# Expert weight bank built by transposing output-row weights on the TensorE, with the low halves taken on the VectorE

## The chip, the core and the metric

The kernel runs on one core of a Trainium2 chip. The metric is the time of one execution on the device in microseconds, given as the median of several runs. The core has a TensorE (PE) for matmuls, a VectorE (DVE), a ScalarE (ACT), a GpSimd (POOL) and a SyncE (SP), which here only issues transfers. Each engine works through its own list of instructions in order, and waits only where a semaphore tells it to. If an instruction waits, everything behind it on the same engine waits too.

## The reference, cut to what matters

Two parts follow each other. The first part conditions 2048 tokens of 256 numbers: layer norms with gains and shifts gathered by token, three small networks, and a two-layer network over the joined result. Its output `u` feeds a mixture of eight experts, of which every token takes the best two.

```
h1 = x @ W1[e].T + (x @ A1[e].T) @ B1[e].T + b1[e]        # W1: (8, 512, 256)
h3 = x @ W3[e].T + (x @ A3[e].T) @ B3[e].T + b3[e]        # W3: (8, 512, 256)
g  = silu(h1) * h3
y  = g @ W2[e].T + (g @ A2[e].T) @ B2[e].T + b2[e]        # W2: (8, 256, 512)
out = x + sum over the two chosen experts of gate * y
```

A and B are low-rank (LoRA) factors of rank 16. They can be added to the weight itself, since `x @ (W + B A).T` is the same sum.

## The kernel before

The kernel never computes the LoRA products token by token. It builds a **bank** of merged weights first: for each expert e the matrices W1, W3 and W2, transposed, with the LoRA product added, times 64. Each number is kept as two 16-bit halves: `w_hi` is the sum rounded to f16, `w_lo` is what the rounding left. An expert has six parts (h = 0 to 5) of 128 x 512 numbers: h 0 and 1 are W1, 2 and 3 are W3, 4 and 5 are W2. So there are 48 parts.

The bank is built while the first part of the reference runs. The tokens go through that part in eight **blocks** of 256 (b = 0 to 7), and block b carries the six parts of expert b between its own steps. The order of the work on each engine is written out by hand in `block_of`, once for each engine; blocks 2 and later run as hardware loops, and the last ones are written out because they no longer prepare norms for later blocks. For one part of the bank:

- SP loads a whole matrix, already transposed on the host (`W1T`, `W3T`, `W2T`), into `w_stage`.
- PE computes the LoRA product of a part into one PSUM bank, `ps_lora` (L1228 for h 0 to 3, L1233 for h 4 and 5). It waits until the DVE has read that bank's former content (`w_sum`).
- DVE's `merge` (L833) adds 64 times the staged weight and writes the f32 sum to `w_full` in SBUF, of which there are three.
- ACT's `high_part` (L591) casts `w_full` to `w_hi`.
- POOL's `low_part` (L426) subtracts `w_hi` from `w_full` and writes `w_lo`.

The block's own steps on PE are: the first layer for its first half of the hidden units (L1244 to L1250), then transposes of the normed tokens of block b+1 (L1206) and their gains (L1214), the first layer's second half, transposes of `u` of block b-1 (L1270), the gain of block b+1 that needs `prod_t` (L1214), the second layer (L1262) and the logits of block b-1 (L1278). A part of the bank stands between any two of these. ACT's order in a block is: part 0, copies of PE's transposes (L596, L599), part 1, `xhat` (L570), `u_high` (L612), `hidden` (L606: the activation after the first layer, which waits for all of the first layer of the block), part 2, copy of `u`'s transposes (L617), parts 3 and 4, `hhat` (L577), part 5. DVE's is: second layer's result (L775) and its statistics, merge 0, centring (L792), merge 1, `shift_x` (L729), `finish_u` (L802), `scale_h` (L736 to L741), merge 2, products (L762, L764), merge 3, product (L770), merge 4, logits (L807 to L813), merge 5, expert indices (L819 to L825).

After block 7 the DVE works out the routing (L963 and on), and then 39 tiles of 128 token slots run through their experts, with matmuls of the two-half bank (L1414, L1430). That last stage needs the whole bank.

## Time and profile before

| | us |
|---|---|
| median of 3 runs | 411.98 (406.89 to 412.58) |
| profiled execution, its own time | 407.43 |
| its span, first to last instruction | 405.7 |
| the eight blocks with their preparation, up to the routing | about 0 to 203 |
| expert tiles | about 216 to 405.7 |

The profiled execution is one run of the program; the rows below are all from it. "us busy" of an engine is the sum of its instructions; "idle before" is the time for which the engine waited just ahead of an instruction, with the instruction that released it. The granted clock of PE is given as a share of 2.4 GHz: 1.00 is the upper level and 0.50 is 1.2 GHz; a stretch with a value between had both.

### The profile page before, as it was taken

How to read it: one execution, taken by the hardware profiler on the slowest of the kernel's cores; microseconds unless marked ns; L12 is line 12 of the kernel's file. 1: busy time of each engine (PE TensorE's matmuls, PEld its weight loads, DVE VectorE, ACT ScalarE, POOL GpSimd, SP SyncE). 2: the span in 40 equal slices, each digit the busy share in tenths (PEclk: the TensorE clock that was granted, in tenths of full speed). 3: DMA queues.
4: the chain of work that ended last, by engine and by line, in shares of the span. 5: the costliest groups of instructions: out<-in, count | busy, mean ns of one | idle time of the engine just before them, and what ended most of it. 6: DMA issues, size and time to landing. Idle time of an engine off the chain costs nothing.

```text
span 405.7 us, 7245 instructions
## 1 busy us (share of the span) xinstructions
PE 333.2 (82%) x1854; PEld 222.3 (55%) x1855; DVE 280.0 (69%) x637; ACT 145.7 (36%) x267; POOL 226.4 (56%) x232
## 2 busy tenths in 40 slices
PE   0274878998888898997348999999999999999980
PEld 0153465675655565765225566656666666666650
DVE  2587375977878787689983767666666766666650
ACT  1341024544444435443310343334334333433430
POOL 5067345786666665665505057666655657566542
PEclk9978777998989869999556999999999999999996
DMA  7981796973544433479205145544554554465432
GB/s 192 383 312 38 237 343 210 378 233 113 144 120 137 130 117 111 141 239 397 86 0 118 41 66 90 93 90 78 90 94 88 81 100 91 80 100 85 72 41 26
DMA packets 43534, 56.66 MB, mean 140 GB/s; under 512 B 24218, under 2 KB 36266, under 8 KB 42730
## 3 DMA queue, kind: packets, MB, share of 16 engines
q1 hardware_dynamic: 34076, 40.16, 32.6%
q0 software_dynamic: 8768, 14.42, 18.5%
q10 hardware_dynamic: 672, 1.87, 1.4%
q8 instruction: 7, 0.11, 0.1%
q14 instruction: 11, 0.09, 0.1%
HBM read 42.13 MB, written 12.12 MB: 134 GB/s over the span
## 4 chain that ended last, share of the span: by engine, by line
PE 50%; DVE 16%; issue 14%; DMA 6%; POOL 5%; ACT 2%; POOLq 2%; DVEq 1%; ACTq 0%
PE bank L1414 20%; PE bank L1430 9%; PE bank L1250 5%; PE bank L1262 4%; PE bank L1422 3%; DMA w_lo<-in_lora 3%; PE bank L1244 2%; DVE region L802 2%; POOL region L412 2%; POOLq L516 2%; POOL region L510 2%; PE bank L1278 1%; DVE region L736 1%; DVE region L738 1%; DVE region L833 1%
## 5 line engine op out<-in xcount | busy, mean ns | idle before, releaser
L1414 PE MATMUL bank<-w_hi,region 128*128 x312 | 100.5, 384 | 3.0 <-issue 1.6
L529 POOL DMA_INDIRECT out_rows<-region x39 | 61.8, 1584 | 64.3 <-ACT region L685 53.6
L426 POOL TENSOR_TENSOR w_lo<-region,w_hi 128x512 f16<-128x512 f32 (+1 forms) x48 | 55.6, 1166 | 19.2 <-ACT w_hi L591 18.8
L510 POOL DMA_INDIRECT region<-u_rows,region x39 | 45.7, 1173 | 26.9 <-issue 23.9
L1414 PE MATMUL bank<-w_lo,region 128*128 x156 | 59.9, 384 | 0.0
L1430 PE MATMUL bank<-w_hi,region 128*128 x312 | 57.5, 273 | 0.8 <-DVE region L1167 0.8
L591 ACT CAST w_hi<-region 128x512 f16<-128x512 f32 (+1 forms) x48 | 29.7, 619 | 64.3 <-DVE region L833 64.1
L1149 DVE SCALAR_TENSOR_TENSOR region<-bank,region 128x512 f32<-128x512 f32 x39 | 27.0, 691 | 36.4 <-PE bank L1414 35.9
L1414 PEld LDWEIGHTS bank<-w_hi,region 128*128 128x128 f16 x312 | 30.8, 99 | 38.2 <-issue 6.8
L1250 PE MATMUL bank<-region 128*128 128x256 f32 x192 | 50.0, 398 | 0.0
L673 ACT ACTIVATE region<-region 128x512 f32<-128x512 f32 x39 | 24.6, 631 | 58.8 <-DVE region L1149 58.8
L833 DVE SCALAR_TENSOR_TENSOR region<-region,bank 128x512 f32<-128x512 f32 x48 | 32.5, 677 | 16.8 <-PE bank L1233 11.4
L1430 PE MATMUL bank<-w_lo,region 128*128 x156 | 42.5, 273 | 0.0
L685 ACT ACTIVATE region<-region 128x256 f32<-128x256 f32 x39 | 19.8, 507 | 60.7 <-DVE region L1167 60.7
L1250 PEld LDWEIGHTS bank<-region 128*128 128x128 f32 x192 | 35.4, 198 | 9.6 <-issue 4.2
L1154 DVE SCALAR_TENSOR_TENSOR region<-bank,region 128x512 f32<-128x512 f32 x39 | 27.0, 691 | 17.4 <-PE bank L1414 16.6
L1430 PEld LDWEIGHTS bank<-w_hi,region 128*128 128x128 f16 x312 | 30.5, 98 | 4.2 <-issue 1.1
L1158 DVE TENSOR_TENSOR region<-region 128x512 f32<-128x512 f32 x39 | 27.0, 692 | 1.6 <-DVE region L1154 0.2
L1162 DVE TENSOR_TENSOR region<-bank,region 128x512 f16<-128x512 f32 x39 | 26.6, 682 | 1.1 <-ACT region L678 1.1
L410 POOL TENSOR_TENSOR region<-region 128x2 f32<-128x2 f32 x24 | 4.9, 206 | 37.5 <-DVE region L746 23.2
L678 ACT CAST region<-bank 128x512 f16<-128x512 f32 x39 | 22.6, 580 | 6.4 <-PE bank L1422 6.3
L1422 PE MATMUL bank<-ident,region 128*128 128x128 f32 x156 | 23.4, 273 | 0.6 <-DVE region L1162 0.6
(174 smaller groups left out, 530.1 us busy)
## 6 DMA issues: line engine op xcount, KB each, us to landing
region<-in_W1T SPq DMA_DIRECT2D x8, 512.0 KB, 3.6
region<-in_W3T SPq DMA_DIRECT2D x8, 512.0 KB, 4.1
region<-in_W2T SPq DMA_DIRECT2D x8, 512.0 KB, 4.4
region<-in_biases SPq DMA_DIRECT2D x1, 3840.0 KB, 15.3
u_rows<-region SPq DMA_DIRECT2D x8, 256.0 KB
region<-in_xT SPq DMA_DIRECT2D x1, 1536.0 KB, 12.7
region<-in_x SPq DMA_DIRECT2D x1, 1280.0 KB, 10.8
region<-in_biases SPq DMA_DIRECT2D x1, 1280.0 KB, 11.3
```

The costliest lines, as they stand in the source:

```text
L426: pool.tensor_tensor(w_lo[:, ds(e * WE + h * HALF, HALF)], w_full[h % 3], w_hi[:, ds(e * WE + h * HALF, HALF)], ALU.subtract).then_inc(S.w ...
L510: pool.indirect_dma_start(rows_in[i % RB], None, u_rows, bass.IndirectOffsetOnAxis(ap=slot_rows[:, 0, i:i + 1], axis=0)).then_inc((S.rows0 ...
L529: pool.indirect_dma_start(out, bass.IndirectOffsetOnAxis(ap=slot_rows[:, 1, i:i + 1], axis=0), y_gated[i % 2], None, compute_op=ALU.add).t ...
L591: act.copy(w_hi[:, ds(e * WE + h * HALF, HALF)], w_full[h % 3]).then_inc(S.w_hi, 1)
L833: dve.scalar_tensor_tensor(w_full[h % 3], w_stage[h // 2][:, (h % 2) * HALF:(h % 2 + 1) * HALF], WSCALE, ps_lora[:, :], mul, add).then_inc ...
L1149: dve.scalar_tensor_tensor(h1_sb[v], ps_h1[v][:, :], inv, biases[:, ds(at, H)], mul, add).then_inc(S.h1, 1)
L1154: dve.scalar_tensor_tensor(h3_sb[v], ps_h3[v][:, :], inv, biases[:, ds(at + H, H)], mul, add).then_inc(S.h3, 1)
L1158: dve.tensor_tensor(g_sb[v], h3_sb[v], silu_sb[v], mul).then_inc(S.g, 1)
L1250: last = pe.matmul(o, int_w1[:, w + n, hid], prod[:, n * BT:(n + 1) * BT], start=False, stop=(w == 0 and n == DC - 1))
L1414: last = pe.matmul(bank_[:, :], rowsT[q][:, (part_ + c) * P:(part_ + c + 1) * P], w_[:, ds(at + (w + c * H), H)], start=(n == 0), stop=(n ...
L1422: last = pe.transpose(ps_gT[:, n * P:(n + 1) * P], g_sb[v][:, n * P:(n + 1) * P], ident[:, :])
L1430: last = pe.matmul(ps_y[:, 0:D], g_[v][:, c * P:(c + 1) * P], w_[:, ds(at + (2 * DC * H + c * D), D)], start=(n == 0), stop=(n == len(pass ...
```

## The change

The weights now come by output row (`W1`, `W3`, `W2`, not transposed on the host). PE transposes them itself: ahead of each part's LoRA product it issues four 128 x 128 f32 transposes of `w_stage` against the identity into `ps_lora`, and the LoRA matmul then accumulates on top of them. ACT's `high_part` reads the sum from PSUM, times 64, and writes `w_hi`. DVE's `merge` reads the same PSUM bank, times 64, subtracts `w_hi` and writes `w_lo`. POOL's `low_part` and the buffers `w_full` are gone, and so are the two ACT instructions at the start that scaled the LoRA factors by 64 (L559). Waits change with this: PE's next part waits for `w_lo` (it waited for `w_sum`), DVE's merge waits for ACT's `w_hi` of the same part, ACT's `high_part` waits for PE itself, and SP's next load waits for PE.

```diff
@@ -303,8 +302,8 @@
 
             def load_weights(e, parts):
                 for p in parts:
-                    w = (a.W1T, a.W3T, a.W2T)[p]
-                    after(sp, S.w_sum, (e - 1) * HALVES + 2 * p + 2)
+                    w = (a.W1, a.W3, a.W2)[p]
+                    after(sp, S.lora_ps, (e - 1) * HALVES + 2 * p + 2)
                     sp.dma_start(w_stage[p], w[ds(e * P, P), :]).then_inc((S.w1s_in, S.w3s_in, S.w2s_in)[p], 16)
 
             def load_lora(e, columns, used):
...
@@ -420,12 +419,6 @@
             def rstd_c(b):
                 rstd(c_mv[:, :, 1], c_ve, c_rs, S.c_mv, (b + 1) * KB, S.c_ve, S.c_rstd, b + 1)
 
-            def low_part(e, h):
-                n = e * HALVES + h
-                pool.wait_ge(S.w_hi, n + 1)
-                pool.tensor_tensor(w_lo[:, ds(e * WE + h * HALF, HALF)], w_full[h % 3],
-                                   w_hi[:, ds(e * WE + h * HALF, HALF)], ALU.subtract).then_inc(S.w_lo, 1)
-
             def u_low(b):
                 pool.wait_ge(S.u_hi, b + 1)
                 pool.tensor_tensor(u_split[:, :, D:], u, u_split[:, :, 0:D], ALU.subtract).then_inc(S.u_lo, 1)
...
@@ -555,9 +536,6 @@
 
             act.dma_start(lora_f, a.lora).then_inc(S.lora_in, 16)
             act.wait_ge(S.lora_in, 16)
-            for n, columns in enumerate((LA13, LA2)):
-                act.activation(lora_f[:, columns], lora_f[:, columns], ACT.Copy, scale=WSCALE).then_inc(S.lora_scaled, 1)
-            act.wait_ge(S.lora_scaled, 2)
             for half in (slice(0, LORA // 2), slice(LORA // 2, LORA)):
                 act.copy(lora_h[:, half], lora_f[:, half]).then_inc(S.lora_hi, 1)
 
...
@@ -587,8 +565,8 @@
 
             def high_part(e, h):
                 n = e * HALVES + h
-                act.wait_ge(S.w_sum, n + 1)
-                act.copy(w_hi[:, ds(e * WE + h * HALF, HALF)], w_full[h % 3]).then_inc(S.w_hi, 1)
+                act.wait_ge(S.lora_ps, n + 1)
+                act.activation(w_hi[:, ds(e * WE + h * HALF, HALF)], ps_lora[:, :], ACT.Copy, scale=WSCALE).then_inc(S.w_hi, 1)
 
             def copy_T(b):
                 act.wait_ge(S.xT_ps, b + 1)
...
@@ -826,12 +804,9 @@
 
             def merge(e, h):
 
-                n = e * HALVES + h
-                dve.wait_ge(S.lora_ps, n + 1)
-                dve.wait_ge((S.w1s_in, S.w3s_in, S.w2s_in)[h // 2], (e + 1) * 16)
-                after(dve, S.w_lo, n - 2)
-                dve.scalar_tensor_tensor(w_full[h % 3], w_stage[h // 2][:, (h % 2) * HALF:(h % 2 + 1) * HALF],
-                                         WSCALE, ps_lora[:, :], mul, add).then_inc(S.w_sum, 1)
+                dve.wait_ge(S.w_hi, e * HALVES + h + 1)
+                dve.scalar_tensor_tensor(w_lo[:, ds(e * WE + h * HALF, HALF)], ps_lora[:, :], WSCALE,
+                                         w_hi[:, ds(e * WE + h * HALF, HALF)], mul, sub).then_inc(S.w_lo, 1)
 
             def split_table(kinds, n):
 
...
@@ -1222,16 +1197,22 @@
                     pe.wait_ge(S.lora_k0_in, 16 * 7)
                 elif h in (0, 4):
                     pe.wait_ge(S.lora_k13_in if h == 0 else S.lora_k2_in, 16 * e)
-                after(pe, S.w_sum, n)
+                if h % 2 == 0:
+                    pe.wait_ge((S.w1s_in, S.w3s_in, S.w2s_in)[h // 2], (e + 1) * 16)
+                after(pe, S.w_lo, n)
+                for t in range(HALF // P):
+                    row = t * D + (h % 2) * P if h < 4 else (t % 2) * H + ((h % 2) * 2 + t // 2) * P
+                    pe.matmul(ps_lora[:, t * P:(t + 1) * P], w_stage[h // 2][:, row:row + P], ident[:, :], is_transpose=True,
+                              start=(t == 0), stop=False, skip_group_check=True)
                 if h < 4:
                     a0, b0 = (h // 2) * D + (h % 2) * P, LB.start + (h // 2) * H
                     last = pe.matmul(ps_lora[:, :], lora_k[0:3 * R, a0:a0 + P], lora_k[0:3 * R, b0:b0 + H],
-                                     start=True, stop=True)
+                                     start=False, stop=True, skip_group_check=True)
                 else:
                     for c in range(2):
                         a0, b0 = LA2.start + ((h % 2) * 2 + c) * P, LB.start + 2 * H
                         last = pe.matmul(ps_lora[:, c * D:(c + 1) * D], lora_k[0:3 * R, a0:a0 + P],
-                                         lora_k[0:3 * R, b0:b0 + D], start=True, stop=True)
+                                         lora_k[0:3 * R, b0:b0 + D], start=False, stop=True, skip_group_check=True)
                 last.then_inc(S.lora_ps, 1)
 
             def layer1(b, c, between):
...
@@ -1497,8 +1478,7 @@
         "aw": f(i["aw"]),
         "int_W1": f(i["int_W1"]), "int_w2g": f(np.concatenate([i["int_W2"], i["Wg"].T], axis=1)),
         "norm_rows": f(np.concatenate([i["int_b2"], i["int_g"], i["int_be"]])),
-        "W1T": by_chunk(i["W1"].transpose(0, 2, 1)), "W3T": by_chunk(i["W3"].transpose(0, 2, 1)),
-        "W2T": by_chunk(i["W2"].transpose(0, 2, 1)),
+        "W1": by_chunk(i["W1"]), "W3": by_chunk(i["W3"]), "W2": by_chunk(i["W2"]),
         "lora": f(np.concatenate([er(i["A1"]), er(i["A3"]), er(i["B1"].transpose(0, 2, 1)),
                                   er(i["B3"].transpose(0, 2, 1)), er(i["B2"].transpose(0, 2, 1)),
                                   er(i["A2"])], axis=1)),
...
```

The order of the steps on each engine is otherwise as it was. The next rows show two places in block 1, as the engines' lists stand. First PE, from part 2 of the bank to the second layer, before the change (L1228 is the LoRA product, L1250 the first layer, L1270 the transposes of `u`, L1214 a gain, L1262 the second layer):

```order
L1228 MATMUL bank<-region 128x512 [waits w_sum]
L1250 MATMUL bank<-region 128x256 x4
L1270 MATMUL bank<-ident,region 128x128 [waits u]
L1270 MATMUL bank<-ident,region 128x128 x3
L1228 MATMUL bank<-region 128x512 [waits w_sum]
L1214 MATMUL bank<-region 128x256 [waits prod_t]
L1214 MATMUL bank<-region 128x256
L1262 MATMUL bank<-region 128x256 [waits c,zT]
```

The same place in the changed kernel (L1205 is the new transpose, L1209 the LoRA product, L1231 the first layer, L1251 the transposes of `u`, L1189 a gain, L1243 the second layer):

```order
L1205 MATMUL bank<-ident,region 128x128 [waits w_lo,w3s_in]
L1205 MATMUL bank<-ident,region 128x128 x3
L1209 MATMUL bank<-region 128x512
L1231 MATMUL bank<-region 128x256 x4
L1251 MATMUL bank<-ident,region 128x128 [waits u]
L1251 MATMUL bank<-ident,region 128x128 x3
L1205 MATMUL bank<-ident,region 128x128 [waits w_lo]
L1205 MATMUL bank<-ident,region 128x128 x3
L1209 MATMUL bank<-region 128x512
L1189 MATMUL bank<-region 128x256 [waits prod_t]
L1189 MATMUL bank<-region 128x256
L1243 MATMUL bank<-region 128x256 [waits c,zT]
```

Four transposes stand ahead of each LoRA product, and the first of them carries the wait for `w_lo`. Second, ACT in the same block, from `hidden` on, before the change (L606 is `hidden`, L591 a part's high half, L617 the copy of `u`'s transposes):

```order
L606 ACTIVATE region<-bank,region 128x256 [waits l2_ps,l1_ps]
L606 ACTIVATE region<-bank,region 128x256
L591 CAST w_hi<-region 128x512 [waits w_sum]
L617 COPY region<-bank 128x512 [waits uT_ps]
L591 CAST w_hi<-region 128x512 [waits w_sum] x2
```

And in the changed kernel (L584 is `hidden`, L569 a part's high half, L595 the copy):

```order
L584 ACTIVATE region<-bank,region 128x256 [waits l2_ps,l1_ps]
L584 ACTIVATE region<-bank,region 128x256
L569 ACTIVATE w_hi<-bank 128x512 [waits lora_ps]
L595 COPY region<-bank 128x512 [waits uT_ps]
L569 ACTIVATE w_hi<-bank 128x512 [waits lora_ps] x2
```

The high half of part 2 keeps its place behind `hidden`, and reads PSUM. Third, DVE's merge 2 in the same block, with its neighbours, first before (L741 statistics, L833 the merge, L746 moments) and then in the changed kernel (L719, L808, L724):

```order
L741 BN_STATS region<-region 128x6
L833 SCALAR_TENSOR_TENSOR region<-region,bank 128x512 [waits w_lo,w3s_in,lora_ps]
L746 BN_AGGR region<-region 128x2 [waits h_st]
```

```order
L719 BN_STATS region<-region 128x6
L808 SCALAR_TENSOR_TENSOR w_lo<-bank,w_hi 128x512 [waits w_hi]
L724 BN_AGGR region<-region 128x2 [waits h_st]
```

The merge stays where it was and waits for ACT in place of PE.

## Rows read from the trace of the kernel before

**Rows 1.** Stretches of blocks 1 to 6, and block 7 with routing; busy us per engine

```profile
core 0: us, PE busy (x) PEld busy (x) DVE busy (x) ACT busy (x) POOL busy (x), PEclk, DMA share, GB/s
68.36:83.93 15.57, 14.73 (x77) 10.61 (x76) 13.85 (x32) 8.56 (x17) 11.59 (x15) 1.00 0.85 299
83.93:102.41 18.48, 16.49 (x78) 11.56 (x77) 14.60 (x41) 8.68 (x18) 14.17 (x17) 0.91 0.53 172
102.41:122.25 19.84, 16.42 (x77) 11.42 (x77) 16.36 (x39) 8.71 (x17) 13.17 (x16) 0.91 0.46 130
122.25:142.64 20.39, 16.80 (x77) 11.74 (x76) 16.57 (x42) 8.97 (x18) 13.35 (x17) 0.89 0.43 127
142.64:161.81 19.17, 17.62 (x78) 12.21 (x77) 15.89 (x39) 8.33 (x16) 11.63 (x14) 0.85 0.37 109
161.81:176.63 14.82, 14.70 (x77) 10.61 (x77) 10.57 (x28) 7.36 (x15) 8.96 (x9) 1.00 0.47 132
176.63:202.97 26.34, 16.82 (x88) 12.37 (x87) 25.19 (x88) 8.68 (x15) 15.18 (x15) 0.81 0.68 265
```

**Rows 2.** Timeline of DVE in block 3: start, us, engine, line, operation, idle before

```profile
123.72 2.02 DVE L824 COPY top<-region 128x16 f32 x1 [0.16 <-DVE region L819]
130.58 1.11 DVE L729 SCALAR_TENSOR_TENSOR region<-region 128x2 f32<-128x2 f32 x1 [0.57 <-POOL region L412]
```

**Rows 3.** Lines L824, L729 and L802 on DVE: durations in ns, min/median/max

```profile
L824 DVE COPY top<-region x8: 159/221/2018, 85.1 to 202.2; 128x16 f32<-128x16 f32 x4, 128x16 f32 x4
L729 DVE SCALAR_TENSOR_TENSOR region<-region x8: 141/1106/3126, 18.0 to 150.8; 128x2 f32<-128x2 f32 x8
L802 DVE SCALAR_TENSOR_TENSOR region<-region x16: 471/473/1453, 75.0 to 194.8; 128x256 f32<-128x256 f32 x16
```

**Rows 4.** Timeline of POOL at the first of these moments

```profile
123.41 2.29 POOL L426 TENSOR_TENSOR w_lo<-region,w_hi 128x512 f32 x2
```

**Rows 5.** Timeline of PE in block 6, at the upper clock

```profile
166.41 1.09 PE L1206 MATMUL bank<-ident,region 128*128 128x128 f32 x8
167.34 0.60 PE L1214 MATMUL bank<-region 96*128 x4
170.03 1.99 PE L1250 MATMUL bank<-region 128*128 128x256 f32 x8
171.86 0.60 PE L1270 MATMUL bank<-ident,region 128*128 128x128 f32 x4
175.32 1.06 PE L1278 MATMUL bank<-region 128*128 128x8 f32 x8
```

**Rows 6.** Lines L833 (DVE), L591, L678, L606 (ACT): durations in ns

```profile
L833 DVE SCALAR_TENSOR_TENSOR region<-region,bank x48: 643/678/689, 49.6 to 195.4; 128x512 f32<-128x512 f32 x48
L591 ACT CAST w_hi<-region x48: 602/618/633, 50.3 to 197.0; 128x512 f16<-128x512 f32 x24, 128x512 f32 x24
L678 ACT CAST region<-bank x39: 566/585/586, 227.4 to 391.8; 128x512 f16<-128x512 f32 x39
L606 ACT ACTIVATE region<-bank,region x16: 466/470/475, 61.9 to 186.0; 128x256 f32<-128x256 f32 x16
```

**Rows 7.** Timeline of PE in block 2, where its clock falls, and in block 7

```profile
96.18 0.39 PE L1228 MATMUL bank<-region 48*128 48x512 f16 x1 [1.59 <-DVE region L833]
97.13 3.55 PE L1262 MATMUL bank<-region 128*128 128x256 f32 x8
186.77 1.99 PE L1262 MATMUL bank<-region 128*128 128x256 f32 x8
```

**Rows 8.** Timeline of ACT at the start and of ACT and DVE in block 0

```profile
16.21 1.15 ACT L559 ACTIVATE w_lo<-w_lo 128x512 f32<-128x512 f32 x2 [11.68 <-DMA w_lo<-in_lora]
61.12 0.73 ACT L629 ACTIVATE region<-bank,w_lo 128x4 f32<-128x4 f32 x4 [5.13 <-PE bank L1332]
61.66 0.69 DVE L833 SCALAR_TENSOR_TENSOR region<-region,bank 128x512 f32<-128x512 f32 x1 [1.98 <-PE bank L1228]
```

**Rows 9.** Timeline of DVE at the end of block 7

```profile
195.36 0.67 DVE L833 SCALAR_TENSOR_TENSOR region<-region,bank 128x512 f32<-128x512 f32 x1
```

17 lines of the change are left out of this document (2 added, 15 removed).

## The prediction

> **What bounds the kernel now.** I read the stretches by block first. Only the part up to about 203 us is touched; the expert stage behind it reads the same bank in the same order, so I carry its time over unchanged. Inside the touched part there are two kinds of block. In block 1 (68.36 to 83.93 us) and block 6 (161.81 to 176.63) PE is busy for 14.7 us of 15.57 and of 14.82: PE sets their length [rows 1]. Blocks 2 to 5 (83.93 to 161.81, 77.88 us, 19.5 each) are longer with the same steps on PE; there DVE is busy 14.6 to 16.6 us a block, and PE waits for its merges, as for 1.59 us ahead of part 3 in block 2 [rows 1, 7]. After block 7 DVE runs alone to the routing (25.2 us busy of 26.34) [rows 1].
>
> The timeline of DVE shows why it is so full in blocks 2 to 5. A copy of 128x16 takes 2.02 us and a 128x2 operation 1.11 us [rows 2], though the shortest of their kind take 0.16 and 0.14 us [rows 3]. The copy ends at 125.74, as a pair of POOL's `low_part` ends (123.41 to 125.70 [rows 4]), and the other comes right behind POOL's L412, where the next pair begins. `finish_u` (L802) has 0.47 us as its usual time and 1.45 as its longest [rows 3]. So POOL's work costs DVE about 1.86 + 0.97 + 0.98 = 3.8 us in such a block.
>
> **The change part by part.**
>
> *POOL's low halves go.* POOL was not the bound, so its 48 operations of 1.15 us (half of a pair's 2.29 [rows 4]) are worth nothing by themselves; what is given back is DVE's 3.8 us in each of blocks 2 to 5. That is worth something only until PE is the bound.
>
> *DVE.* Merge stays one 128x512 operation with one PSUM and one SBUF operand. The nearest rows are the old form itself, 0.64 to 0.69 us [rows 6]; I take 0.68. Zero net, and either end moves the round below by under 0.05 us.
>
> *ACT.* The high half now reads PSUM. The same conversion out of PSUM takes 0.585 us in the expert stage, against 0.618 out of SBUF [rows 6]: 0.03 us less, nothing.
>
> *PE.* It gains 4 transposes for each part, 24 in a block. Eight such transposes (L1206) start at 166.41 and the next group at 167.34: 0.93 / 8 = 0.116 us; I take 0.44 us for four [rows 5]. That is 6 x 0.44 = 2.6 us in a block: 14.7 becomes 17.3 us of PE work. At 1.2 GHz it would be 0.88 for four.
>
> Here a rule of the Trainium skill can be set against the row. "TensorE: Matmul & The Clock Gate", Part 4 (PE-mode transpose), gives about 275 ns for a 128x128 bf16 transpose in a kernel's context. By that, an estimate from the page, four would take 1.1 us and a block 4 us more than by my sum; the trace has 116 ns from start to start, so the row decides.
>
> *The waits.* This is the larger term. All six parts go through one PSUM bank. Before, the bank was free once DVE had read it, one step behind PE. Now PE -> ACT -> DVE must pass before the next four transposes may start: about 0.60 (high half) + 0.68 (low half) [rows 6] and 0.3 for three signals = 1.6 us after each LoRA product, if ACT and DVE are free. Between the products PE has other work, and I lay it beside the 1.6 us:
> - part 0 to 1: four matmuls of the first layer, 1.9 us [rows 5], cover it, unless DVE is still in its statistics ahead of merge 0: 0 to 0.4 us.
> - part 1 to 2: transposes, gains and half a layer, over 3 us: covered.
> - part 2 to 3: ACT's high half of part 2 stands behind `hidden`, which waits for the whole first layer. From the end of the product: 1.83 (rest of the layer, 170.03 to 171.86 [rows 5]) + 0.15 + 0.84 (`hidden`, two of 0.47 that overlap a little [rows 6]) + 0.60 + 0.10 + 0.68 + 0.06 = 4.2 us. PE has 1.83 + 0.5 of its own (L1270 [rows 5]). It waits 1.9 us. DVE is held at merge 2 too, with the products for the next block behind it.
> - part 3 to 4: gain and second layer, 2.1 us: covered.
> - part 4 to 5: the logits, 1.0 us (L1278 [rows 5]): PE waits 0.6 us.
> - part 5 to 0 of the next block: half a layer, 2 us: covered.
>
> So 2.5 to 2.9 us of waits, and a block of 17.3 + 2.8 = 20.1 us, with or without POOL's collisions. DVE's own work, at most 16.6 - 3.8 = 12.8 us, fits under that.
>
> *Block by block*, against the stretches of rows 1:
> - Start: ACT loses the two scalings, 1.15 us on the chain into the first norms [rows 8]. A little is lost again where PE waits for its own inputs: -1.0.
> - Block 0: `hidden` waits for the networks' bias (ACT L629 ends at 61.85 [rows 8]); merge 2 can end only at 61.85 + 0.84 + 0.6 + 0.1 + 0.68 = 64.1, and it ended at 62.35 [rows 8]. That is 1.75, then the transposes of parts 3, 4 and 5 (1.3) and about 0.5 more of wait at part 5: +3.5.
> - Block 1: 20.1 - 15.6 = +4.5.
> - Blocks 2 to 5: 4 x 20.1 - 77.9 = +2.5. The 3.8 us given back per block go here: into PE's transposes and its waits.
> - Block 6: 14.7 + 2.6 + 2.6 = 19.9, against 14.8: +5.1.
> - Block 7 and routing: PE reaches its second layer (186.77 [rows 7], 10.1 us after the block's start) three us later, by 4 x 0.44 and the wait at part 3. The last merge (195.36 [rows 9]) ran without waiting; now it needs ACT's high half, which stands behind ACT's last copies of `u`: the round of 1.6 us and what ACT is late, some 1.9. Together, less what POOL no longer takes, +4.6.
>
> Sum: -1.0 + 3.5 + 4.5 + 2.5 + 5.1 + 4.6 = +19.2 us with PE at its upper clock wherever it was there before or fell only for DVE.
>
> *PE's clock.* Behind a wait of 1.59 us in block 2 the granted clock fell, and the second layer took 3.55 us; in block 7 without such a wait it took 1.99 [rows 7]. That is 1.6 us a time. The clock's share is 0.85 to 0.91 in each of blocks 2 to 5, and 1.00 in blocks 1 and 6, where PE hardly waits [rows 1]. The wait at part 3 will be 1.9 us in each of blocks 1 to 6, at the same place ahead of the second layer, but PE has more work around it. Between no fall and six I take three: +4.8.
>
> Total +24: 407.4 + 24 = 431.4 us for an execution like the profiled one. The median before is 4.6 us above that execution, and the runs lie at both levels (406.89, 411.98, 412.58), so I put the forecast at **432 us**.
>
> **Rivals.**
>
> *The clock falls everywhere.* Six falls are 9.6 us: 407.4 + 19.2 + 9.6 = 436, with the median's level 441. For it: blocks 2 to 5, with a wait of this kind, all have a clock below 1.00 [rows 1]. Against: PE is fuller here. The same part of "TensorE: Matmul & The Clock Gate" says that transposes don't count as PE being busy in the same way; by that the new work would not hold the clock up, and this rival would be the case. In the rows the eight transposes of block 6 ran at 2.4 GHz, with matmuls around them, which doesn't decide it. Chance 0.22.
>
> *PE's own work alone decides, not slower.* If the round over ACT and DVE were hidden, above all at part 3, blocks would be 17.3 us: block 0 +1.5, block 1 +1.8, blocks 2 to 5 69.2 - 77.9 = -8.7, block 6 +2.6, the end +2.6, the start -1.0: -1.2 us, 406 to 411. It decides from the point where the wait at part 3 is under about 0.5 us. For it: DVE's collisions are real and worth 15 us over four blocks, and every clock fall of blocks 2 to 4 (1.6 us each) would go too. Against: ACT's list puts the high half behind `hidden`. Chance 0.12; a third of that is faster by over 2%.
>
> *The new operations are dearer than their rows.* f32 transposes that run like f32 matmuls (L1250: 1.99 us for eight passes of 256 columns [rows 5]) would take about 0.24 us each, +3 us in each of eight blocks: 455 us. Or the two readers of one PSUM bank disturb each other. Nothing in the trace speaks for it, since the existing transposes have the same operands. Chance 0.06.
>
> **How the numbers follow.** Forecast 0.60, with its own range of 423 (no falls and 1 us of waits covered per block) to 439; clock everywhere 0.22; not slower 0.12; dearer 0.06. The range for eight in ten is 420 to 443: it takes in the forecast and the first rival, and leaves out the last two. A measurement of this kernel can tell about 2% (8 us) from no change, so slower means over 420. Slower 0.87, within 2% 0.09, faster 0.04.
>
> **What would show it.** Right: blocks 1 to 6 all take about 20 us from start to start; DVE's small operations (the old L824, L729) are at 0.15 us; PE waits some 1.9 us for DVE ahead of part 3's transposes and 0.6 ahead of part 5's, in every block, and DVE waits for ACT at merge 2; four transposes take 0.44 us; the expert stage is as long as before. Wrong: blocks of 17 to 18 us (the waits are hidden), blocks 2 to 5 clearly shorter than 19.5, a merge or high half over 0.75 us, transposes over 0.15 us at the upper clock, or a different length of the expert stage.

## The result, and the profile after

The changed kernel takes **432.67 us** (median of 10 runs, 431.14 to 433.24), beside 407.05 us (400.96 to 414.83, 10 runs) for the kernel before on the same chip. The kernel before has runs at about 401, 407 and 412 us; the ratio compares the runs of each kernel that lie within 1.5% of its fastest, and is 1.072 (95% interval 1.066 to 1.078). The change made the kernel slower by 25.6 us by medians. The profiled run took 432.46 us, its span is 429.8 us against 405.7: +24.1 us.

The busy time of the engines over the whole span, from the page of the profile after:

```profile
PE 357.2 (83%) x2046; PEld 244.6 (57%) x2047; DVE 263.2 (61%) x637; ACT 142.9 (33%) x265; POOL 170.0 (40%) x184
```

DVE lost 16.8 us of busy time (280.0 before) and POOL 56.4 (226.4); PE gained 24.0 (333.2). ACT has nearly the same (142.9, and 145.7 before). So three engines have less or equal work, and only PE got busier. Part of that busy time is work done at the lower clock, as the stretches show.

The stretches of blocks 1 to 6, each from the first matmul of the block's first layer to the next, as in [rows 1], and the first 26.34 us of block 7 (start:end, length, busy us per engine, granted clock):

```profile
core 0: us, PE busy (x) PEld busy (x) DVE busy (x) ACT busy (x) POOL busy (x), PEclk, DMA share, GB/s
69.35:90.81 21.46, 19.33 (x101) 14.48 (x100) 13.25 (x33) 8.14 (x16) 6.00 (x10) 0.92 0.71 248
90.81:111.23 20.42, 17.84 (x101) 13.28 (x100) 13.72 (x39) 8.34 (x17) 6.53 (x10) 1.00 0.42 135
111.23:133.97 22.74, 19.61 (x102) 14.26 (x101) 13.82 (x39) 8.35 (x17) 6.53 (x10) 0.92 0.39 125
133.97:155.96 21.99, 19.41 (x101) 14.38 (x101) 13.95 (x39) 8.33 (x17) 6.16 (x10) 0.92 0.35 105
155.96:178.70 22.74, 19.65 (x101) 14.42 (x101) 13.82 (x39) 8.35 (x17) 4.41 (x7) 0.92 0.31 102
178.70:200.16 21.46, 19.33 (x102) 14.47 (x101) 10.10 (x27) 6.58 (x13) 2.10 (x3) 0.92 0.33 96
200.16:226.50 26.34, 19.81 (x112) 15.22 (x111) 16.98 (x69) 8.39 (x14) 5.45 (x7) 0.88 0.63 243
```

The last row is not the counterpart of the last one of [rows 1], it only has the same length: DVE's operation that ends the stretch there (L1062 at 202.97, here L1037) starts at 228.25, so block 7 with the routing takes 28.09 us where it took 26.34.

Against [rows 1] there is now one kind of block. Blocks 1 and 6, once 15.6 and 14.8 us, take 21.5; blocks 2 to 5, once 19.5 on average, take 22.0. Block 2 is the only one with the clock at 1.00 throughout, and at 20.42 us it is the clean price of a block. DVE is busy 13.7 to 14.0 us in blocks 2 to 5 and POOL 4.4 to 6.5: neither bounds anything by its sum.

PE's timeline around part 3 (the transposes are L1205, the LoRA products L1209 and L1214, the first layer L1225 and L1231, the second layer L1243, the logits L1259), with lines from blocks 1 to 5:

```profile
79.72 0.60 PE L1205 MATMUL bank<-ident,region 128*128 128x128 f32 x4
80.25 0.39 PE L1209 MATMUL bank<-region 48*128 48x512 f16 x1
84.70 0.66 PE L1205 MATMUL bank<-ident,region 128*128 128x128 f32 x4 [1.71 <-DVE w_lo L808]
...
104.92 0.66 PE L1205 MATMUL bank<-ident,region 128*128 128x128 f32 x4 [1.95 <-DVE w_lo L808]
106.05 1.89 PE L1243 MATMUL bank<-region 128*128 128x256 f32 x8
110.33 0.66 PE L1205 MATMUL bank<-ident,region 128*128 128x128 f32 x4 [0.63 <-DVE w_lo L808]
...
127.15 3.00 PE L1243 MATMUL bank<-region 128*128 128x256 f32 x8
129.94 1.06 PE L1205 MATMUL bank<-ident,region 128*128 128x128 f32 x4
...
131.36 1.06 PE L1259 MATMUL bank<-region 128*128 128x8 f32 x8
133.06 0.66 PE L1205 MATMUL bank<-ident,region 128*128 128x128 f32 x4 [0.64 <-DVE w_lo L808]
...
135.46 1.92 PE L1231 MATMUL bank<-region 128*128 128x256 f32 x4
...
171.83 3.30 PE L1243 MATMUL bank<-region 128*128 128x256 f32 x8
```

Three things are to be read there. The transposes of a part and the product behind them start 80.25 - 79.72 = 0.53 us apart. PE waits 1.7 us (blocks 1 and 6) or 1.95 us (blocks 2 to 5) for DVE's low half ahead of part 3, and 0.42 or 0.63 us ahead of part 5. And the second layer behind the long wait takes 1.89 us in some blocks and 3.00 or 3.30 in others; these are places at which the granted clock falls. In block 3 it is 0.50 from 128 to 131 us and back at 1.00 from 132 to 134 (the logits at 131.36 take 1.06 us and four transposes 0.66, as in block 2); then it is 0.50 a second time, from 135 to 138, at the start of block 4 (L1231 took 1.92 us at 135.46, and takes 1.03 at the upper clock).

ACT, DVE and POOL in block 2, around the same wait:

```profile
101.46 1.32 POOL L424 TENSOR_TENSOR region<-region 128x512 f16<-128x512 f32 x1 [3.43 <-ACT region L590]
101.79 1.53 DVE L716 TENSOR_TENSOR region<-region 128x512 f32<-128x512 f32 x1
102.68 0.84 ACT L584 ACTIVATE region<-bank,region 128x256 f32<-128x256 f32 x2 [1.30 <-PE bank L1231]
103.41 0.60 ACT L569 ACTIVATE w_hi<-bank 128x512 f32 x1
104.17 0.69 DVE L808 SCALAR_TENSOR_TENSOR w_lo<-bank,w_hi 128x512 f32 x1
...
113.30 0.17 DVE L802 COPY top<-region 128x16 f32 x1 [0.15 <-DVE region L797]
```

The high half of part 2 (103.41) stands on ACT behind `hidden` (102.68), which waits for PE. DVE's small copy takes 0.17 us where it took 2.02 [rows 2]. And one more operation of DVE is long: L716, 1.53 us beside a last conversion of POOL's (L424), of which the prediction did not speak.

The costliest groups of the new round (line, engine, busy us and mean ns, idle before it and what ended it):

```profile
L1205 PE MATMUL bank<-ident,region 128*128 128x128 f32 x192 | 32.8, 297 | 21.7 <-DVE w_lo L808 21.7
L808 DVE SCALAR_TENSOR_TENSOR w_lo<-bank,w_hi 128x512 f16<-128x512 f32 (+1 forms) x48 | 33.0, 688 | 62.5 <-ACT w_hi L569 62.3
L569 ACT ACTIVATE w_hi<-bank 128x512 f16<-128x512 f32 (+1 forms) x48 | 28.7, 598 | 70.1 <-PE bank L1209 44.4
```

Each engine of the round waits for the one before it: PE for DVE (21.7 us over the kernel), DVE for ACT (62.3), ACT for PE. The operations themselves have nearly the durations of [rows 6] (688 and 598 ns, where 678 and 618 were the medians). The 192 transposes are busy for 32.8 us, 0.68 for four.

### The profile page after: what moved, and what is told of

Same layout as the page of the kernel before. It is cut to its first block, busy times and chain, and to the rows that moved or that the text cites. A ratio compares the mean times of both kernels' runs of the same rounds, so it can differ in the third digit from the quotient of the medians.

```text
span 429.8 us, 7529 instructions
## 1 busy us (share of the span) xinstructions
PE 357.2 (83%) x2046; PEld 244.6 (57%) x2047; DVE 263.2 (61%) x637; ACT 142.9 (33%) x265; POOL 170.0 (40%) x184
## 4 chain that ended last, share of the span: by engine, by line
PE 55%; issue 13%; DVE 13%; DMA 6%; ACT 5%; POOL 3%; POOLq 2%; DVEq 1%; ACTq 1%
PE bank L1395 19%; PE bank L1411 8%; PE bank L1231 6%; PE bank L1205 5%; PE bank L1243 4%; DVE w_lo L808 3%; PE bank L1403 3%; DMA w_lo<-in_shiftZ 3%; PE bank L1225 3%; ACT w_hi L569 2%; PE bank L1209 2%; POOLq L497 2%; DVE region L716 2%; POOL region L491 1%; ACT region L548 1%
## 5 line engine op out<-in xcount | busy, mean ns | idle before, releaser
L808 DVE SCALAR_TENSOR_TENSOR w_lo<-bank,w_hi 128x512 f16<-128x512 f32 (+1 forms) x48 | 33.0, 688 | 62.5 <-ACT w_hi L569 62.3
L491 POOL DMA_INDIRECT region<-u_rows,region x39 | 44.9, 1150 | 27.3 <-issue 24.7
L569 ACT ACTIVATE w_hi<-bank 128x512 f16<-128x512 f32 (+1 forms) x48 | 28.7, 598 | 70.1 <-PE bank L1209 44.4
L1231 PE MATMUL bank<-region 128*128 128x256 f32 x192 | 51.4, 407 | 0.0
L1205 PE MATMUL bank<-ident,region 128*128 128x128 f32 x192 | 32.8, 297 | 21.7 <-DVE w_lo L808 21.7
L1205 PEld LDWEIGHTS bank<-ident,region 128*128 128x128 f32 x192 | 24.6, 154 | 31.1 <-DVE w_lo L808 22.8
L1231 PEld LDWEIGHTS bank<-region 128*128 128x128 f32 x192 | 36.2, 202 | 9.9 <-issue 4.5
L1129 DVE SCALAR_TENSOR_TENSOR region<-bank,region 128x512 f32<-128x512 f32 x39 | 26.9, 690 | 15.6 <-PE bank L1395 15.6
```

Source lines behind the costliest of these rows:

```text
L491: pool.indirect_dma_start(rows_in[i % RB], None, u_rows, bass.IndirectOffsetOnAxis(ap=slot_rows[:, 0, i:i + 1], axis=0)).then_inc((S.rows0 ...
L569: act.activation(w_hi[:, ds(e * WE + h * HALF, HALF)], ps_lora[:, :], ACT.Copy, scale=WSCALE).then_inc(S.w_hi, 1)
L808: dve.scalar_tensor_tensor(w_lo[:, ds(e * WE + h * HALF, HALF)], ps_lora[:, :], WSCALE, w_hi[:, ds(e * WE + h * HALF, HALF)], mul, sub).th ...
L1129: dve.scalar_tensor_tensor(h3_sb[v], ps_h3[v][:, :], inv, biases[:, ds(at + H, H)], mul, add).then_inc(S.h3, 1)
L1205: pe.matmul(ps_lora[:, t * P:(t + 1) * P], w_stage[h // 2][:, row:row + P], ident[:, :], is_transpose=True, start=(t == 0), stop=False, sk ...
L1231: last = pe.matmul(o, int_w1[:, w + n, hid], prod[:, n * BT:(n + 1) * BT], start=False, stop=(w == 0 and n == DC - 1))
```

## The experiments

Ten kernels ran, six of them derived from one of the two kernels by a single edit, the rest by two or three. Those of a_high2_first, a_ulow_late, a_both and b_low_dve share one chip, on which the kernel before has a median of 407.62 us; b_plus_transposes, a_no_transposes, b_keep_reduce and b_best another (406.62); b_keep_shift and b_keep_shift_ulow a third (407.19).

### The wait at part 3: is it hidden's place in ACT's order?

The theory: ACT's high half of part 2 stands behind `hidden`, and therefore so does everything behind it in the round. The edit swaps the two, in blocks 0 to 7:

```diff
-                hidden(b)
                 high_part(b, 2)
+                hidden(b)
```

> The changed kernel, with ACT's high half of part 2 ahead of `hidden` instead of behind it. Theory A (two causes share the wait at part 3: `hidden` in blocks 0, 1, 6 and 7, and in blocks 2 to 5 DVE, which is late because POOL's `u_low` holds up its second 128x512 operation of scale_h): the 1.7 us wait goes in blocks 1 and 6 and most of it in 0 and 7, while blocks 2 to 5 keep 1.9 us. About 6 us faster than the changed kernel, some 426 us. Rival B (ACT's order alone makes the wait in every block): 1.9 us less in all, about 13 us faster. Rival C (the wait is covered by something else, and the cost of the change is PE's transposes alone): no difference.

Measured: **425.94 us** (424.76 to 427.83), 1.0465 [1.041, 1.052] of before, 6.7 us less than the changed kernel. PE ahead of part 3 in blocks 1 and 2:

```profile
83.75 0.66 PE L1205 MATMUL bank<-ident,region 128*128 128x128 f32 x4 [1.42 <-DVE w_lo L808]
103.80 0.65 PE L1205 MATMUL bank<-ident,region 128*128 128x128 f32 x4 [1.79 <-DVE w_lo L808]
```

The time came as expected, but the wait moved by only 0.15 us in blocks 2 to 5 (1.95 to 1.79) and 0.3 in block 1, where it was expected to go; it is gone only in blocks 6 and 7. So ACT's order is one cause, and in blocks 1 to 5 there is a second one behind it. A time that agrees with a theory is not yet the theory's proof: most of the 6.7 us came elsewhere. Blocks 2 to 5 were 85.67 us (89.86 to 175.53) where they had been 87.89, and block 6 was 17.85, 3.6 less. In blocks 1 to 6 this execution has three stretches of PE at the lower clock where the changed kernel has five. At about 1.7 us each (worked out below) that is half of the gain, and it isn't shown that the edit brought it: where the clock falls differs between executions.

The second suspect is DVE. L716 takes 1.53 us beside POOL's `u_low`, and merge 2 stands behind it. POOL's `u_low` of the block before is put behind the `rstd_h` of the block that follows:

```diff
-                u_low(b - 1)
...
                     rstd_h(b + 2)
+                    u_low(b - 1)
+                else:
+                    u_low(b - 1)
```

> The changed kernel, with POOL's `u_low` behind its rstd of the h norm, so that it can't run beside DVE's scale_h. Theory A: DVE's second operation of scale_h falls from 1.53 to 0.70 us in blocks 2 to 5, but merge 2 is then held by `hidden`, so that the wait at part 3 falls only from 1.94 to 1.7 us: about 1 us in all. Rival (DVE's lateness alone makes the wait in blocks 2 to 5): 0.83 us in each of four blocks, 3.3 us.

Measured: **432.48 us** (430.21 to 436.6), 1.0615 [1.053, 1.070]: no gain. The wait did not move:

```profile
103.47 0.66 PE L1207 MATMUL bank<-ident,region 128*128 128x128 f32 x4 [1.95 <-DVE w_lo L810]
```

DVE's operation did fall (L718, the old L716, takes 0.69 us), and DVE then waits 0.89 us for ACT ahead of merge 2. With `hidden` still in front, ACT's high half comes as late as before, and DVE earlier is of no use. Both edits together:

> The changed kernel with both edits. Theory A: in blocks 2 to 5 the wait at part 3 falls from 1.9 to about 1.1 us (DVE's own steps ahead of merge 2), in blocks 1 and 6 to nothing: about 9 to 10 us faster than the changed kernel, more than the sum of the two edits made alone (6 + 1). If the causes were independent, the gains would just add up.

Measured: **421.82 us** (419.5 to 423.24), 1.0346 [1.029, 1.040], 10.9 us less than the changed kernel, where the two alone gave 6.7 and 0.2. In block 2, and block 6 as a stretch:

```profile
104.13 0.66 PE L1207 MATMUL bank<-ident,region 128*128 128x128 f32 x4 [0.95 <-DVE w_lo L810]
```

```profile
172.48:190.33 17.85, 17.43 (x101) 13.46 (x100) 10.10 (x27) 6.49 (x13) 2.09 (x3) 1.00 0.37 115
```

In block 2 of this kernel the second of `scale_h`'s operations takes 0.69 us again, where L716 took 1.53. Now the wait is halved (in block 1 it is 0.58 us, in block 6 it is gone). Two operations end at nearly the same time ahead of merge 2, and only taking both away shows what either costs. Block 6 (17.85 us) is what a block takes with the transposes and almost no wait; it is PE's own work, 17.43 us, and near the 17.3 of the prediction. But even this kernel is 14.2 us over before: with the wait at part 3 halved, the PE work that the change adds remains, and so do the 0.64 us ahead of part 5 and a clock of 0.92 in three of blocks 2 to 5.

### The two halves of the price: transposes and round

The kernel before, with four transposes written ahead of each LoRA product into the same bank; the product then overwrites them. No wait is added, only PE's work and its wait for the weights:

```diff
+                for t in range(HALF // P):
+                    row = t * D + (h % 2) * P if h < 4 else (t % 2) * H + ((h % 2) * 2 + t // 2) * P
+                    pe.matmul(ps_lora[:, t * P:(t + 1) * P], w_stage[h // 2][:, row:row + P], ident[:, :], is_transpose=True,
+                              start=True, stop=True, skip_group_check=True)
```

> The kernel before, with the changed kernel's four transposes of `w_stage` ahead of each LoRA product, into the same bank; the LoRA product then overwrites them, so they are work for PE alone and everything else is as before. Theory A: four cost 0.53 to 0.59 us in place (changed kernel), so blocks 1 and 6, which PE bounds, grow by 3.2 us each; in blocks 2 to 5, which DVE bounds, they are hidden at parts 0 to 3, but lengthen PE's way from merge 2 to parts 4 and 5, for which DVE waits: 1.1 to 1.6 us a block. With blocks 0 and 7 some 14 to 17 us slower than before. Rival (blocks 2 to 5 hide them all): 9 to 11 us. Rival (the round PE-ACT-DVE-PE is most of the change's loss): under 8 us.

And the other way round, the changed kernel without its transposes. It leaves the expert weights out of the bank, so that only the LoRA product is split into halves:

```diff
-                for t in range(HALF // P):
-                    row = t * D + (h % 2) * P if h < 4 else (t % 2) * H + ((h % 2) * 2 + t // 2) * P
-                    pe.matmul(ps_lora[:, t * P:(t + 1) * P], w_stage[h // 2][:, row:row + P], ident[:, :], is_transpose=True,
-                              start=(t == 0), stop=False, skip_group_check=True)
...
-                                     start=False, stop=True, skip_group_check=True)
+                                     start=True, stop=True)
```

> The changed kernel without its transposes: the LoRA product alone goes through PE, ACT and DVE, so the weights themselves are left out of the bank. What stays is the longer round and the waits. Theory A (PE sets the blocks, and each wait is counted from the end of the LoRA product, so it neither shrinks nor grows): 48 x 0.55 = 26 us less than the changed kernel, some 406 us, about level with before: the round's waits (2.5 us a block) and the collisions given back (3.8 us in four blocks) nearly cancel. Rival (without the transposes the waits grow and fill the place): 415 us or more.

Measured: b_plus_transposes **418.60 us** (418.44 to 419.34), 1.037 [1.027, 1.047], 12.0 us over before by medians; a_no_transposes **419.32 us** (419.04 to 420.26), 1.038 [1.028, 1.048], 12.7 us over. Together 24.7, and the whole change costs 25.6. So each half of the change, alone, costs about half of the price; that they add up is no proof that they are independent, since the second also gives DVE's collisions back and works at a lower clock. For b_plus_transposes 12.0 us lies between the two expectations (14 to 17, and 9 to 11 if blocks 2 to 5 hide the transposes). The expectation of about 406 for the round alone missed by 13 us; its rival, 415 or more, held.

Two stretches of each (blocks 2 and 6 of b_plus_transposes, then blocks 1, 3 and 6 of a_no_transposes):

```profile
88.77:108.00 19.23, 17.71 (x101) 13.28 (x100) 16.66 (x39) 8.54 (x17) 12.94 (x16) 1.00 0.43 140
168.92:186.18 17.26, 17.26 (x102) 13.39 (x101) 10.10 (x27) 7.15 (x14) 9.05 (x10) 1.00 0.44 127
```

```profile
67.11:88.80 21.69, 19.07 (x78) 13.27 (x77) 13.04 (x33) 7.56 (x15) 6.37 (x10) 0.79 0.77 265
109.77:129.79 20.02, 16.53 (x77) 11.35 (x77) 13.74 (x39) 8.32 (x17) 6.53 (x10) 0.91 0.36 111
171.09:189.86 18.77, 16.43 (x77) 11.33 (x77) 10.02 (x27) 6.91 (x14) 2.10 (x3) 0.91 0.37 106
```

With the transposes on top of before, block 6 is 17.26 us and PE never idle: 2.4 us over the 14.82 of [rows 1], against a forecast of 2.6 for the transposes. Its clock is at 1.00 in blocks 2 and 6, and in blocks 1, 3 and 5 as well; blocks 2 and 3 had 0.91 before [rows 1]. Without the transposes the clock is at 0.79 to 0.92 in every block, and block 3 (20.02 us) is no shorter than before. Here is what happened to the missing 13 us: where the transposes leave, the waits grow, and PE does more of the rest at the lower clock. In blocks 1 to 6 PE is idle for 19.6 us in all, where the changed kernel has 15.6; and it is busy for 103.2 us with work that takes about 6 x 14.7 = 88 us at the upper clock, so that the lower clock costs it some 15 us, where it costs the changed kernel 8.4 (worked out below). That is 4 us more by waits and some 6 by the clock. At part 3 in block 3:

```profile
124.37 0.39 PE L1205 MATMUL bank<-region 48*128 48x512 f16 x1 [2.33 <-DVE w_lo L808]
```

The wait is 2.33 us where the changed kernel has 1.94: of the 0.59 us that four transposes took, 0.39 became waiting. Ahead of part 5 it stays at 0.64.

A rule can be set beside this. The Trainium skill, "TensorE: Matmul & The Clock Gate", Part 4 (PE-mode transpose), says that transposes don't count as work of PE in the same way, and that the full clock doesn't come with them. If they counted for nothing, PE would be as idle to the clock as before, and fall as before. These runs speak against it: with 24 transposes more, blocks 1 to 6 have 1.00 in all but block 4 (0.92), and without them blocks 2 to 5 have 0.85 to 0.91 [rows 1]. It isn't settled by that: with the transposes PE also waits less for DVE at part 3 (0.39 us in block 2, where it was 1.59). The pair of changed kernels says the same: with transposes the clock is below 1.00 in five of blocks 1 to 6, at 0.92, without them in all six, at 0.79 to 0.92, but there too the waits differ.

### The low halves alone on DVE

The kernel before, with `low_part` moved from POOL to DVE, ahead of the next merge, and nothing else:

```diff
             def merge(e, h):
...
+                if h:
+                    low(e, h - 1)
+                elif not isinstance(e, int) or e:
+                    low(e - 1, HALVES - 1)
```

> The kernel before, with the weights transposed on the host as before, but with the low halves moved from POOL to DVE (one more 128x512 operation with two SBUF inputs for each part, ahead of the next merge). PE's path has neither the transposes nor the longer round. My theory (the change loses by PE's transposes and the round PE-ACT-DVE-PE, and wins by ending POOL's collisions with DVE): DVE has about 12.8 + 3.7 = 16.5 us of work in a block of 2 to 5, the block falls from 19.5 to about 17.5 us, blocks 1 and 6 stay within 1 us: 395 to 403 us, 1 to 3% faster than before. Rival (a low half on DVE is what costs, since DVE bounds blocks 2 to 5): no faster than before, 405 to 412 us.

Measured: **414.85 us** (413.44 to 418.3), 1.020 [1.014, 1.027]; my figure (395 to 403) missed by 12 us. The rival (no faster) held in direction, and lies 3 us too low. The interval reaches below 2%, so that it isn't shown to be slower by that much. Block 2 as a stretch, then the timeline of DVE and PE at two waits in block 3 (L811 the low half, L824 the merge, L1220 the LoRA product), and DVE's second `scale_h` operation over the whole bank stage:

```profile
85.44:105.51 20.07, 16.54 (x77) 11.54 (x77) 17.23 (x44) 8.85 (x18) 7.00 (x10) 0.91 0.48 157
```

```profile
111.33 0.39 PE L1220 MATMUL bank<-region 48*128 48x512 f16 x1 [1.47 <-DVE region L824]
...
118.45 0.68 DVE L811 TENSOR_TENSOR w_lo<-region,w_hi 128x512 f32 x1
...
119.78 0.39 PE L1220 MATMUL bank<-region 48*128 48x512 f16 x1 [2.09 <-DVE region L824]
```

```profile
L720 DVE TENSOR_TENSOR region<-region 128x512 f32<-128x512 f32 x8 | 9.7, 1215 | 0.3
```

The collisions with the low halves are gone, but 6 x 0.6 = 3.6 us of low halves went onto DVE, in front of the merge that PE waits for. And a collision that the kernel before has only in block 5 is now in each of blocks 1 to 5: L720 takes 1.53 us there, beside POOL's `u_low`, as L716 does in the changed kernel. DVE is busy for 17.23 us in block 2 and 17.47 in block 3, where it had been 14.60 and 16.36: together they cost more than the old collisions did. That is why the changed kernel's fused form matters: there, merge and low half are one operation of 0.69 us, and DVE's sum falls. In the changed kernel DVE is busy for 13.7 to 14.0 us in these blocks, so it wasn't the sum of DVE's work that made it slower.

### Keeping POOL, without its collisions

If 3.8 us a block are lost to collisions, the kernel before should gain from taking them away alone. The two copies of 128x16 (L824, and the next line for the second table) become reductions over an axis of length one, which give the same values:

```diff
-                dve.tensor_copy(top[:, ds(b * KB * 8, KB * 8)], top_now).then_inc(S.top_e, 1)
...
+                dve.tensor_reduce(top[:, ds(b * KB * 8, KB * 8)].rearrange("p (n o) -> p n o", o=1),
+                                  top_now.rearrange("p (n o) -> p n o", o=1), AX_X, ALU.max).then_inc(S.top_e, 1)
```

> The kernel before, with DVE's two small copies of the sorted logits (L824, L825) written as reductions over an axis of one element. SBUF (SBUF State Buffer page of the Trainium skill) says that a reduction never takes the port shared with POOL; by that the 2.02 us of L824 in blocks 2 to 4 fall to 0.16. Theory (collisions with POOL are on DVE's path): up to 1.9 us in each of three blocks, 4 to 6 us faster than before. Rival (a collision just moves on to DVE's next operation with two SBUF inputs, or PE's part of the block takes over): under 2 us.

Measured: **401.14 us** (399.18 to 404.9, 12 runs) against 406.62 (401.08 to 414.71, 23 runs): 5.5 us less by medians, as expected; but the ratio, taken as for the result, is 0.995 [0.989, 1.000], and doesn't show a gain. None of its runs is above 404.9 us, where 18 of the 23 of the kernel before are; its fastest are only 2 us below theirs. What the trace shows is in the blocks. In block 3:

```profile
102.53:119.71 17.18, 14.91 (x78) 10.61 (x77) 14.77 (x40) 8.75 (x17) 12.13 (x15) 1.00 0.44 123
104.01 0.17 DVE L824 TENSOR_REDUCE top<-region 128x16 f32 x1 [0.16 <-DVE region L819]
```

The operation takes 0.17 us with POOL's pair beside it (103.72 to 106.00), where the copy takes 2.02 [rows 2], or 2.78 in b_plus_transposes. Block 3 is 17.18 us with the clock at 1.00, where [rows 1] has 19.84 and 0.91. Blocks 4 and 5 are 17.42 us each, and block 2, which had no such collision (its copy took 0.18 us before), stays at 18.29. "SBUF — State Buffer" of the Trainium skill, section "Who interferes with whom", says that a reduction never contends with GpSimd and a copy can; the trace agrees, 0.17 us against 2.02.

Three kernels that were to take the next collision away too were no faster. In the first, `shift_x` (L729) is put on POOL, DVE waits for it, and POOL does the second low half and `u_low` behind `rstd_h`; in the second, DVE doesn't wait and POOL keeps its order; the third is the second with `u_low` behind `rstd_h`. All have the reductions.

```diff
+                pool.tensor_tensor(x_ve, x_mv[:, :, 0], x_rs, ALU.mult).then_inc(S.x_ve, 1)
+                pool.wait_ge(S.x_ve, 2 * b + 2)
+                pool.tensor_tensor(x_nm, x_ve, minus_one, ALU.mult).then_inc(S.x_nm, 1)
...
-                dve.scalar_tensor_tensor(x_nm, x_mv[:, :, 0], -1.0, x_rs, mul, mul).then_inc(S.x_nm, 1)
```

> The kernel before, with DVE's collisions taken out and POOL kept: the small copies as reductions, `shift_x` (L729) done by POOL itself behind its rstd, and POOL's second low half and `u_low` moved behind its rstd of the h norm, away from DVE's scale_h. Theory (DVE bounds blocks 2 to 5 and 3.8 us a block of that are collisions): the blocks fall from 19.5 to between 16 and 17 us, 9 to 14 us faster than before, 393 to 398 us. Rival (PE, POOL's own chain or moved collisions take over): under 4 us.

> The kernel before with the two small copies as reductions, and with `shift_x` (L729) on POOL behind its rstd, DVE not waiting for it; POOL's low halves stay in their old places. Theory (DVE's collisions set blocks 2 to 5 until PE is the bound at about 15.5 us): L729's 1.11 + 0.57 us and most of L802's 0.98 go from DVE's path, the blocks fall from 17.4 us (with the reductions alone) to about 16, and with the clock staying up some 4 to 6 us are gained over the reductions alone: 395 to 398 us. Rival (POOL's pair of low halves just meets DVE's next operation, scale_h, as in the version that also moved low halves about): within 1.5 us of the reductions alone, 400 us.

> The same, with POOL's `u_low` moved behind its rstd of the h norm as well. Theory: `u_low` met DVE's scale_h or held the norm's rstd back; without that up to 0.8 us a block less, 392 to 397 us. Rival: `u_low` then delays POOL's low halves 2 and 3 and the gather, and nothing is gained.

Measured: b_best **405.38 us** (403.47 to 409.09), 1.003 [0.998, 1.008]; b_keep_shift **407.86** (403.81 to 410.5), 1.006 [1.000, 1.012]; b_keep_shift_ulow **405.38** (402.23 to 406.05), 1.004 [0.998, 1.009]. All missed; none is better than b_keep_reduce. DVE's timeline in b_best (block 3), then DVE, POOL and PE in b_keep_shift (block 3):

```profile
111.71 1.65 DVE L807 SCALAR_TENSOR_TENSOR region<-region 128x256 f32<-128x256 f32 x2 [1.68 <-POOL region L422]
119.63 0.69 DVE L840 SCALAR_TENSOR_TENSOR region<-region,bank 128x512 f32<-128x512 f32 x1 [1.05 <-POOL w_lo L433]
```

```profile
111.72 2.27 POOL L433 TENSOR_TENSOR w_lo<-region,w_hi 128x512 f32 x2
113.13 1.41 DVE L742 TENSOR_TENSOR region<-region 128x512 f32<-128x512 f32 x1 [1.78 <-ACT region L577]
113.94 1.61 POOL L438 TENSOR_TENSOR region<-region 128x512 f16<-128x512 f32 x1
114.57 1.52 DVE L744 TENSOR_TENSOR region<-region 128x512 f32<-128x512 f32 x1
...
117.53 0.39 PE L1236 MATMUL bank<-region 48*128 48x512 f16 x1 [2.58 <-DVE region L841]
```

In b_best DVE waits for POOL twice instead of colliding with it, 1.68 us for the shift and 1.05 us for a low half, whose buffer the merge needs; and L807 still takes 1.65 us for its two, with a low half of POOL's beside it. In the other two the collision is not removed but handed on. In b_keep_shift, with L729 gone from DVE, POOL's pair and then `u_low` run beside L742 and L744, which take 1.41 and 1.52 us; in b_keep_reduce the same two (L736 and L738 there) take 0.68 and 0.69. In b_keep_shift_ulow the first of them still takes 1.40 us, the second 0.69. In b_keep_shift the merge comes later (PE waits 2.58 us for it in block 3, 1.48 before), and the second layer behind it takes 2.70 us. Here changing the operation's kind mended a collision, and moving the work moved the bill.

## Why the prediction was right

The forecast was 432 us, the median is 432.67; the sum was +24 us on the profiled run, whose span grew by 24.1 and whose time by 25.0. The mechanism is shown: waits at part 3 and part 5 at their forecast places and lengths, DVE's small copy no longer held up, the expert stage nearly unchanged (it begins 24.8 us later and ends 24.1 later). But that the sum hits to 1 us is in part luck, because errors cancelled. By its own steps, with the lower clock told apart (its price is worked out below):

| step | forecast | measured |
|---|---|---|
| start | -1.0 | -1.0 |
| block 0 | +3.5 | +2.0 |
| block 1 | +4.5 | +4.2 and 1.7 of clock |
| blocks 2 to 5 | +2.5 | +5.0 and 5.0 of clock |
| block 6 | +5.1 | +5.0 and 1.7 of clock |
| block 7 and routing | +4.6 | +1.75 |
| PE's clock | +4.8 | 8.4, in the rows above |
| sum | +24 | +25.3 at the routing's gap, +24.1 at the end |

**Blocks of 20.1 us.** The clean block 2 took 20.42. The waits were right: 1.95 and 0.63 against 1.9 and 0.6, 1.7 and 0.42 in block 1. The mis-sized term is four transposes. I took 0.44 us from eight in a row (by [rows 5] 0.93 / 2 is 0.46); alone among other work they take 0.53, and 0.59 behind a wait, six times a block: 0.5 to 0.9 us more. The better row was there: the four transposes L1270 start at 171.86 [rows 5], and the product behind them at 172.39, 0.53 us later. The wait ahead of part 1 (0 to 0.4 us) was zero in blocks 1, 2, 4 and 6 and 0.5 in 3 and 5, which is on average what blocks 2 to 5 were given. The 0.3 us for signals had no row; the round took 1.63 us (the product of part 4 ends at 108.70, the next transposes start at 110.33), so it was right.

**The wait at part 3 has two causes.** The prediction put it on ACT's order alone. In blocks 1 to 5, DVE too is late, by L716's collision with `u_low`. Either alone would hold the wait near its length, which a_high2_first and a_ulow_late show, and both together halve it.

**PE's clock.** The forecast was three falls of 1.6 us. The price was right, and the count was not: in blocks 1 to 6 the clock falls five times. Two falls are behind the wait at part 3 (L1243 takes 3.00 and 3.30 us in blocks 3 and 5), as forecast. The other three are at the start of blocks 1, 4 and 6, where I had expected none: in block 4 L1225 and L1231 take 1.48 and 1.92 us, where they took 1.13 and 1.03 in block 2. What each costs follows from laying the same steps beside each other. From part 3's transposes to the end of the block it is 7.96 us in block 3 (126.01 to 133.97) and 6.31 in block 2, a difference of 1.65, and 1.70 in block 5; from the start of a block to the second group of L1231 it is 4.47 or 4.48 us in blocks 1, 4 and 6 and 2.80 in block 3, so 1.7 each. Together they are 8.4 us, against +4.8. Before the change block 1 and block 6 had none, and those of blocks 2 to 5 are in the 77.9 us that the forecast was measured against.

**Block 0.** I held merge 2 behind the networks' bias, up to 64.1. It ended at 60.24, earlier than before (62.35), because that work on PE starts earlier and is shorter now. Before and after:

```profile
56.04 5.04 PE L1332 MATMUL bank<-w_lo,region 128*128 128x2 f32 x24 [1.75 <-ACT w_lo L622]
```

```profile
54.00 3.39 PE L1313 MATMUL bank<-w_lo,region 128*128 128x2 f32 x24 [0.91 <-ACT w_lo L600]
```

The same 24 products take 1.65 us less and start 2.04 us earlier (1.0 of it is the kernel's start); the mean is 344 ns before and 275 now. In both kernels PE's clock falls within this group, from 1.00 to 0.50 at about 56 us, so that the group that starts earlier has more of its products at the upper clock. The term of +1.75 was in fact below nothing. What came after it ate the gain: PE was at the lower clock until about 66 us in both kernels (the second layer takes 3.62 us now and 3.46 before), and the new transposes take 1.02 us for four ahead of part 3. PE also waits 1.50 us ahead of part 5, where it waited 0.87. From the end of merge 2 to the end of the block it is 9.11 us, where it was 6.01.

**Block 7 and routing.** PE reaches its second layer 13.3 us after the block's start (10.1 before), and DVE's last merge starts 23.17 us after it (18.73 before, [rows 9]): +3.2 and +4.4, near the forecast. What I left without a number is what DVE regains after it. Before (DVE, and one of three operations that POOL has in that time), and after:

```profile
195.96 5.37 DVE L963 TENSOR_SCALAR region<-iota_p,region 128x128 f16<-128x128 f16 x16
...
197.17 1.36 POOL L495 IOTA region<- 128x1248 f16 x1
```

```profile
223.94 2.68 DVE L938 TENSOR_SCALAR region<-iota_p,region 128x128 f16<-128x128 f16 x16
```

Sixteen operations take 2.68 us instead of 5.37. Before, POOL works beside them for 3.7 us; now only the end of its `IOTA`, 0.3 us, falls beside them. That POOL is the cause is likely by this and not shown by a run of its own; the 2.7 us are the whole difference between +4.4 and +1.75.

**The rivals.** *The clock falls everywhere* (436 to 441) was wrong in its place: only two of the six waits at part 3 have a fall behind them. But with the three at the starts of blocks there are five, and 8.4 us is nearer to its 9.6 than to my 4.8. That the sum came out even so is the luck in it: block 0 and block 7 took 4.4 us less than I had counted. *PE's own work alone decides* fell: the waits are there, and a_both, with the wait at part 3 halved, is still 14.2 us slower than before. Its blocks 2 to 5 took 83.0 us and not 69.2, for there the clock still falls (0.92 in three of them) and 0.95 and 0.64 us of the waits are left. Its ground was too large as well: it counted 15 us of collisions over four blocks, but the copy is held up in three of them only (1.97, 2.02 and 1.84 us; 0.18 in block 2). *The new operations are dearer* was right in direction only, by a fifth to a third and not double.

## What to carry to other kernels

When work on one shared buffer goes round several engines, price the whole round (here product, high half, low half: some 1.6 us), look for what stands ahead of each step in its engine's own order, and expect two things to hold the same wait; take both away in one run before judging either. When you price falls of PE's clock, look for more of them than the longest wait suggests: here three of five came at the start of a block. And where an operation suffers beside POOL, change what kind of operation it is before moving the work: swapping copies for reductions took nearly 2 us off each of three copies and 5.5 us off the median (the ratio doesn't show it), moving work between DVE and POOL gave nothing.
